# Per-type tables of a graph transformer: products on 32 rows, half-tile row scatters, and the final update as a staggered loop

## The edit

Products of the tables. `edge_w` now holds 32 columns a type, `unit(a, i)` picks 32 rows (two heads) and 16 edge types, and a tile still has 8 units a side of 512 columns each, but four of them (k and v of two units) lie on four different quarters of the rows. PSUM has three banks a side; to make room, h, q/k/v and the turned k and v share one bank (`node_ps`), and in the table stage `Update` uses one bank for its transposes and products. The loads of the types go ahead of where they are used (`load_types`): in the table stage behind the first four of a tile, for a later tile, and in layer 1 the Update takes the same registers.

Scatters. A piece is half a tile (16 edge types, 16 KB a row), in a ring of three buffers that runs on across tiles; POOL's q scatter stands after the first of the two.

Final stage. Each engine's loop now works on several groups in one turn, each step on another group, over NGP + 8 turns; the gathers have a ring of four, f_lin two banks. The semaphores of Update are shared between stages, and so all are cleared ahead of the final stage too.

```diff
-TP = 8
-TG = 4
+TP = 16
+RING = 3
+ROWS = 32
+UNITS = 8
+BANKS = 3
...
-    def by_type(pe, out, turned, w, k):
-
-        for b in range(2):
-            t = pe.value_load(block_t[0:1, 2 * k + b:2 * k + b + 1], min_val=0, max_val=NT - 1)
+    def load_types(pe, k):
+
+        return [pe.value_load(block_t[0:1, 2 * k + b:2 * k + b + 1], min_val=0, max_val=NT - 1) for b in range(2)]
+
+    def by_type(pe, out, turned, w, types):
+
+        for b, t in enumerate(types):
...
-        edge_w = sb(st, "edge_w", [P, 2, RT, HALF])
+        edge_w = sb(st, "edge_w", [P, 2, RT, ROWS])
-        piece = sb(st, "piece", [P, NPC, TP, 2 * D])
+        piece = sb(st, "piece", [P, RING, TP, 2 * D])
-        k_ps = ps(st, "k_ps", [P, 2, 512])
-        v_ps = ps(st, "v_ps", [P, 2, 512])
-        turn_ps = ps(st, "turn_ps", [P, 4, D])
-        qkv_ps = ps(st, "qkv_ps", [P, 512])
-        up = Update(st, "t", nd) if l else None
+        k_ps = ps(st, "k_ps", [P, BANKS, 512])
+        v_ps = ps(st, "v_ps", [P, BANKS, 512])
+        node_ps = ps(st, "node_ps", [P, 4, D])
+        up = Update(st, "t", nd, 2, True) if l else None
...
-            def half_of(a, g):
-                at = (a + g) % 2 * HALF
-                return slice(at, at + HALF)
+            def unit(a, i):
+
+                at = ((a + i // 2) % 2 + i % 2 * 2) * ROWS
+                return slice(at, at + ROWS), slice(i // 4 * (RT // 2), (i // 4 + 1) * (RT // 2))
...
-                    for q in range(NPC):
-                        pool.wait_ge(s_kc, (n * NPC + q + 1) * 2)
-                        pool.wait_ge(s_vc, (n * NPC + q + 1) * 2)
+                    for c in range(NPC):
+                        m = n * NPC + c
+                        pool.wait_ge(s_kc, (m + 1) * (UNITS // NPC))
+                        pool.wait_ge(s_vc, (m + 1) * (UNITS // NPC))
...
                 for n in range(NS):
                     ahead, j = n // GP + LEAD, n % GP
                     pe.wait_ge(s_kvc, n + 1)
-                    for g in range(RT // TG):
-                        if up and ahead < NGP and j == 1:
-                            if g == 2:
+                    for u in range(UNITS // 2):
+                        if u == 0 and n + 1 < NS:
+                            turn_h(pe, n + 1)
+                        if u == 1:
+                            if n + early < NS:
+                                types[n + early] = load_types(pe, n + early)
+                            if up and ahead < NGP and j == 1:
                                 up.turn(pe, ahead)
...
+                        if u == 2 and n + 1 < NS:
+                            multiply_h(pe, n + 1, types)
+                        if u == 3:
+                            if n + 1 < NS:
                                 turn_kv(pe, n + 1)
+                            if up and ahead < NGP and j == 1:
+                                up.multiply(pe, ahead, types)
...
+                        for i in (2 * u, 2 * u + 1):
+                            for a, (bank, s, s_copied) in enumerate(((k_ps, s_k, s_kc), (v_ps, s_v, s_vc))):
+                                rows, ts = unit(a, i)
+                                f = n * UNITS + i
+                                if f >= BANKS:
+                                    pe.wait_ge(s_copied, f - BANKS + 1)
+                                pe.matmul(bank[:, f % BANKS, :], kv_t[rows, n % 2, a, :],
+                                          edge_w[rows, a, ts, :].rearrange("p t o -> p (t o)"),
+                                          start=True, stop=True).then_inc(s, 1)
+
+            def fill(eng, copy, a, n, i, bank, s, s_copied):
+
+                rows, ts = unit(a, i)
+                m = n * NPC + i // (UNITS // NPC)
+                if i % (UNITS // NPC) == 0 and landed + 16 * (m // RING):
+                    eng.wait_ge(s_piece[m % RING], landed + 16 * (m // RING))
...
-        if l < L - 1:
-            clear([name for name in sems if name not in prep_sems | keep])
+        clear([name for name in sems if name not in prep_sems | keep])
...
+            for i in range(NGP + 6):
+                if 0 <= i - 5 < NGP:
+                    multiply_h(i - 5)
+                if 0 <= i - 1 < NGP:
+                    up.multiply(pe, i - 1, types)
+                if 0 <= i - 4 < NGP:
+                    turn_h(i - 4)
+                if i < NGP:
+                    up.turn(pe, i)
...
+                if i + 1 < NGP:
+                    load_group(i + 1)
...
-            for g in range(NGP):
-                up.normalise(dve, g)
-                if g >= 2:
-                    sums(g - 2)
-                up.gate(dve, g)
...
+            for i in range(NGP + 8):
+                if 0 <= i - 7 < NGP:
+                    invert(i - 7)
+                if 0 <= i - 3 < NGP:
+                    up.invert(dve, i - 3)
+                if 0 <= i - 4 < NGP:
+                    up.scale(dve, i - 4)
+                if 0 <= i - 2 < NGP:
+                    up.gate(dve, i - 2)
+                if i < NGP:
+                    up.normalise(dve, i)
+                if 0 <= i - 6 < NGP:
+                    sums(i - 6)
```

More of the change, by code:

```diff
@@ L131, in program @@
     prep = ExitStack()
-    keep = {*(f"t_piece{q}" for q in range(NPC)), "p3_gathered", "p3_info", "p3_x", "c_last", "c_x"}
-    keep |= {f"t_q{r}" for r in range(3)} | {f"{tag}_agg{b}" for tag in ("t", "f") for b in range(2)} | {"f_out"}
+    keep = {*(f"t_piece{r}" for r in range(RING)), "p3_gathered", "p3_info", "p3_x", "c_last", "c_x"}
+    keep |= {f"t_q{r}" for r in range(3)} | {f"{tag}_agg{b}" for tag in ("t", "f") for b in range(4)} | {"f_out"}
     keep |= {f"e_kv{b}{q}" for b in range(2) for q in range(4)}
@@ L816, in copy_kv @@
                 if n >= 2:
-                    act.wait_ge(s_k, (n - 1) * (RT // TG))
-                    act.wait_ge(s_v, (n - 1) * (RT // TG))
-                act.copy(kv_t[:, n % 2], turn_ps[:, 1:3, :]).then_inc(s_kvc, 1)
+                    act.wait_ge(s_k, (n - 1) * UNITS)
+                    act.wait_ge(s_v, (n - 1) * UNITS)
+                act.copy(kv_t[:, n % 2], node_ps[:, 0:2, :]).then_inc(s_kvc, 1)
             @block.tensor
             def _(pe):
+                types = {}
+                early = (LEAD + 1) * GP - 1 if up else 1
+                for k in range(early):
+                    types[k] = load_types(pe, k)
                 if up:
@@ L859, in fill @@
-            def fill(eng, copy, a, n, g, bank, s, s_copied):
-                q, rows = g // 2, half_of(a, g)
-                if g % 2 == 0 and landed + n:
-                    eng.wait_ge(s_piece[q], landed + 16 * n)
-                eng.wait_ge(s, n * (RT // TG) + g + 1)
-                copy(piece[:, q, :, a * D + rows.start:a * D + rows.stop],
-                     bank[:, g % 2, :].rearrange("p (t o) -> p t o", t=TP)).then_inc(s_copied, 1)
+                            pe.wait_ge(s_pri, u // 2 + 1)
@@ new lines, in fill @@
+            def fill(eng, copy, a, n, i, bank, s, s_copied):
[3 more added lines that the diff above has]
+                    eng.wait_ge(s_piece[m % RING], landed + 16 * (m // RING))
+                eng.wait_ge(s, n * UNITS + i + 1)
+                copy(piece[:, m % RING, :, a * D + rows.start:a * D + rows.stop],
+                     bank[:, (n * UNITS + i) % BANKS, :].rearrange("p (t o) -> p t o", o=ROWS)).then_inc(s_copied, 1)
@@ L910, in _ @@
                     ahead, j = n // GP + LEAD, n % GP
[L911 to L912 removed]
+                    for i in range(UNITS):
+                        fill(act, act.copy, 1, n, i, v_ps, s_v, s_vc)
                         if n + 1 < NS:
[L914 removed]
+                            if i == 1:
                                 copy_h(act, n + 1)
[L916 removed]
+                            if i == 3:
                                 copy_qkv(act, n + 1)
[L918 removed]
+                            if i == 5:
                                 copy_kv(act, n + 1)
[L920 to L921 removed]
+                        if up and ahead < NGP:
+                            if i == 2 and j == 1:
                                 up.copy_turned(act, ahead)
[L923 removed]
+                            if i == 7 and j == 1:
                                 up.squash(act, ahead)
[L925 to L927 removed]
+                            if i == 5 and j == 2:
+                                up.root(act, ahead)
+                        if up and i == 2 and j == 0 and LEAD < ahead <= NGP:
                             up.norm(act, ahead - 1)
```

212 lines of the change are left out of this document (92 added, 120 removed).

## What the kernel has to compute

```python
def gt_layer(x, ntype, etype, src, dst, Wk, Wq, Wv, Wa, Watt, Wmsg, pri, skip, g, b):
    k = typed_linear(x, ntype, Wk).reshape(n, H, HS)      # q and v alike
    kT = jnp.einsum('nhd,htdo->nhto', k, Watt)            # one row per node and edge type
    vT = jnp.einsum('nhd,htdo->nhto', v, Wmsg)
    kw = kT[src, :, etype]
    m = vT[src, :, etype]
    a = jnp.einsum('ehd,ehd->eh', kw, q[dst]) * pri[:, etype].T / SQRT_D
    att = edge_softmax(a, dst, n)
    hag = jax.ops.segment_sum((m * att[:, :, None]).reshape(-1, H * HS), dst, num_segments=n)
    h = jax.nn.silu(typed_linear(hag, ntype, Wa))
    alpha = jax.nn.sigmoid(skip[ntype])[:, None]
    h = h * alpha + x * (1.0 - alpha)
    return layernorm(h) * g + b
# two layers, then: layernorm(x + (h @ ff_w + ff_b))
```

## Baseline

| what | value |
|---|---|
| median of three runs | 8050.27 us |
| profiled execution: its time | 8052.19 us |
| its span | 8050.3 us |
| TensorE busy in the span | 4387.3 us (54%) |
| DVE, ACT, POOL busy | 3611.1, 1703.2, 4037.5 us |
| mean granted clock, share of full | 0.687 |
| bytes moved by DMA | 1224.41 MB, mean 152 GB/s |
| table stage of layer 0, of layer 1 | 697.7, 792.8 us |

### Its profile

The page is one execution under the profiler, slowest core; times in us unless marked ns, Lnnn a source line. Parts: engine busy times, 40 slices in busy tenths (PEclk is TensorE's granted clock), DMA queues, the critical chain, the costliest instruction groups (busy, mean ns, idle before and its releaser), DMA issues. The chain is left out here.

```text
span 8050.3 us, 77358 instructions
## 1 busy us (share of the span) xinstructions
PE 4387.3 (54%) x19359; PEld 3132.3 (39%) x19360; DVE 3611.1 (45%) x6709; ACT 1703.2 (21%) x4067; POOL 4037.5 (50%) x4128
## 2 busy tenths in 40 slices
PE   0138884555555555555368885555555555555434
PEld 0113324444444444444323333444444444444423
DVE  1224444444444444444544544444444444444444
ACT  0014441111111111111134442111111111111124
POOL 0543335555555555555334435555555555555453
PEclk9569996666666666666679997666666666666655
DMA  3147774444444444444346764444444444444410
GB/s 66 37 159 302 320 290 123 137 140 140 137 138 143 136 137 143 137 137 143 115 180 273 281 277 137 139 141 137 137 142 138 137 143 138 137 142 137 134 33 21
DMA packets 437457, 1224.41 MB, mean 152 GB/s; under 512 B 169857, under 2 KB 223109, under 8 KB 362224
## 3 DMA queue, kind: packets, MB, share of 16 engines
q0 software_dynamic: 233776, 852.10, 32.4%
q10 hardware_dynamic: 56448, 218.59, 7.2%
q1 hardware_dynamic: 147104, 152.21, 7.0%
HBM read 576.25 MB, written 718.61 MB: 161 GB/s over the span
## 5 line engine op out<-in xcount | busy, mean ns | idle before, releaser
L990 POOL DMA_INDIRECT kv_e<-table_d,row_s x1568 | 1509.0, 962 | 1192.6 <-issue 823.1
L990 POOL DMA_INDIRECT kv_e_<-table_d,row_s_ x1568 | 1507.1, 961 | 1191.5 <-issue 821.2
L1125 PE MATMUL qe_ps<-q_w,of_rank 128*128 (+1 forms) x3168 | 639.8, 356 | 774.3 <-issue 678.1
L1125 PE MATMUL qe_ps_<-q_w_,of_rank_ 128*128 (+1 forms) x3168 | 633.6, 354 | 723.8 <-issue 611.4
L1125 PEld LDWEIGHTS qe_ps<-q_w,of_rank 128*128 128x128 f32 x3168 | 542.3, 255 | 822.5 <-issue 821.8
L1125 PEld LDWEIGHTS qe_ps_<-q_w_,of_rank_ 128*128 128x128 f32 x3168 | 538.0, 253 | 766.9 <-issue 766.2
L1159 PE MATMUL sum_ps_<-pv_,to_rank_ 128*128 128x136 f32 x3136 | 607.1, 378 | 152.6 <-DVE pv_ L1077 152.6
L1159 PE MATMUL sum_ps<-pv,to_rank 128*128 128x136 f32 x3136 | 606.5, 377 | 152.6 <-DVE pv L1077 152.6
L1159 PEld LDWEIGHTS sum_ps_<-pv_,to_rank_ 128*128 128x128 f32 x3136 | 587.8, 282 | 180.9 <-issue 180.9
L1159 PEld LDWEIGHTS sum_ps<-pv,to_rank 128*128 128x128 f32 x3136 | 587.2, 282 | 180.9 <-issue 180.9
L1039 DVE TENSOR_TENSOR to_rank<-lane,local_c 128x512 f32<-128x512 f32 x396 | 255.5, 687 | 735.3 <-remote 680.0
(11 more groups left out here) (376 smaller groups left out, 6682.9 us busy)
## 6 DMA issues: line engine op xcount, KB each, us to landing
part_d<-sums ACTq DMA_DIRECT2D x98, 1088.0 KB
part_d<-sums_ ACTq DMA_DIRECT2D x98, 1088.0 KB
local_b<-local_d SPq DMA_DIRECT2D x100, 512.0 KB
local_b_<-local_d SPq DMA_DIRECT2D x100, 512.0 KB
kv_e<-table_d,row_s POOLq DMA_INDIRECT x1568
kv_e_<-table_d,row_s_ POOLq DMA_INDIRECT x1568
q_w<-q_d SPq DMA_DIRECT2D x100, 64.0 KB
q_w_<-q_d SPq DMA_DIRECT2D x100, 64.0 KB
```

The costliest lines, as they stand in the source:

```text
L990: pool.indirect_dma_start(out=kv_e[:, b, t, :], out_offset=None, in_=table_d, in_offset=bass.IndirectOffsetOnAxis(ap=row_s[:, b, t:t + 1], ...
L1125: last = pe.matmul(qe_ps[:, t * D:(t + 1) * D], of_rank[:, b, t, :], rows, start=True, stop=True)
```

## Measured

The kernel now needs 4.8% less time.

The changed kernel takes 7662.11 us, median of eight runs (7653.94 to 7675.94), against 8047.39 of the kernel before on the same chips (8042.53 to 8053.43): a ratio of 0.9522, 95% interval 0.9511 to 0.9532. Forecast were 7682 us and a range of 7590 to 7900. The profiled span went from 8050.3 to 7661.5 us.

| stretch | forecast gain, us | measured, us |
|---|---|---|
| up to the first gather of edge stage 0 (table stage of layer 0) | 123 | 138.4 |
| edge stage 0 | 0 | 0.8 |
| up to the first gather of edge stage 1 (merge, memset, table stage of layer 1) | 175 | 196.7 |
| edge stage 1 | 0 | 1.5 |
| last gather there to the first normalise of the final stage | -5 | -8.1 |

The account below looks back on a forecast made before the run. It took TensorE to bound the table stages and a chain the final stage. Gains of 123 (layer 0 tables), 173 (layer 1 tables), 2 (memset) and 72 (final stage) sum to 370: 8052 - 370 = 7682 us, range 7590 to 7900.

Parts of the forecast that it names:

- the table terms: Table stages: gains of 123 us in layer 0 (to 575) and 173 us in layer 1 (to 620).
- Four products side by side: Table stages: four 32-row products cost about one unit's 0.97 us, so products fall from 7.8 to 3.9 us a tile.
- The loads two a tile, 1.1 us: Table stages: register loads, median 560 ns, move behind the first four products, covered by the wait for a bank.
- The DMA becomes the bound: Table stages: engines need 8.3 us a tile, below the queue's 10.4 us for a full tile.
- Packets of 16 KB, no gain taken: Table-stage scatters: fixed cost per row would give 16 KB rows 2% more; no gain counted, 2% kept for the range.
- The queue's limit: Rival, table stages: queue holds no more than the best tile's 345 GB/s, 12.1 us a tile; 7898 us, chance 0.06.
- Ring and banks: Table stages: buffer taken 12 us against 15.6 for three pieces, no stall; copies on three banks set 6.0 us a tile.
- The clock: Rival, table stages: TensorE waiting for the queue drops to 1.2 GHz; 8026 us, or 7854 if half the time; chance 0.07.
- The period is that of the busiest engine, TensorE, 9.6 us: Final stage: staggered groups cut the period from 14.9 to 9.6 us, saving 95 us over 18 periods.
- No allowance for the first turns: Final stage: all 18 periods were counted at 9.6 us, saving 95; no extra time for the loop's first turns.
- Clearing, 5 us: Ahead of the final stage: clearing of semaphores, now there too, costs 5 us, between ends of nothing and 11.6.
- the first rival: Table stages: only two products overlap, a tile keeps 10.6 us, layer 0 607 us; total 7755 us, chance 0.12.

## Looking back

### Why the prediction came out as it did

The time came out 20 us under the forecast, inside the range. That it is so near is in part luck: the table terms gave 37 us more than forecast, the final stage with its clearing 21 less. The mechanism of the table stages held but for the sizes below; in the final stage the first turns were left out of the sum, and the period is close in size for a reason that did not hold. What the 32-row products and the earlier loads gave apart was not measured: no run keeps the 64-row products or the old place of the loads.

- **Four products side by side:** held. They start within 0.02 us. Missed in it: that TensorE's busy share would fall. Three banks break many fours into pairs, and a pair costs about what a four costs; the clock fell besides.
- **The loads two a tile, 1.1 us:** mis-sized. They take 0.90 us by median there instead of 0.56, with 0.15 behind each, some 2.1 us a tile. The 0.56 of the earlier trace rows is a median over all stages; in layer 0's table stage it was 0.73 before already. Whether the wait for the queue covers it all was not tried.
- **The DMA becomes the bound:** shown in layer 0 by half the bytes (558.9 to 442.8 us); in layer 1 it is the nearer of two limits. A full tile of 4.26 MB at the 415 GB/s of 600 to 612 us is 10.3 us, an estimate, where the forecast had 10.4.
- **Packets of 16 KB, no gain taken:** the mis-sized term. Leaving as one scatter of 16 KB rows instead of two of 8 KB is worth 12.2 us in layer 0 (2.2%) and 28.1 in layer 1. From first to last row scatter the forecast's gains make 691.0 - 123 = 568 and 787.8 - 173 = 615; with 8 KB rows the stages measure 571.1 and 625.4, without 558.9 and 597.3. These 40 us are more than the whole 37 by which the two table terms fell short.
- **The queue's limit:** the rate over the whole stage is 372 GB/s at a share of 0.90, and 415 at a share of 1.00. That refutes the rival with 345 GB/s. The rule of the Trainium skill that the prediction weighed ("DMA: Bandwidth & Descriptors", "Where 436 GB/s comes from", some 358 GB/s) disagrees with these rows too. The Trainium skill's "HBM Reference", section "Specifications (TRN2)", says that a core which streams alone measures well above its share, about 425 GB/s; these rows agree with that.
- **Ring and banks:** 11.5 us for a buffer against 12 forecast. The fills wait for landed pieces, as the prediction's signs had it, with the queue at 1.00 in such stretches as 600 to 612 us.
- **The clock:** 0.90 and 0.89 in the stages against 0.98 and 0.96 in the earlier trace rows. That rival went a small part of the way. What it cost was not measured apart.
- **The period is that of the busiest engine, TensorE, 9.6 us:** the step that failed in kind. Late periods are 9.1, close in size by luck: without the 3.9 us of loads they stay at 8.6 to 9.1. On the timeline a loop through f_lin, tanh and the copies is as long as TensorE's program; with that loop opened another took over at 9.9 us, and with both opened the mean is 9.25, so what sets the period is open in part. A staggered loop is a chain again wherever a result is used by an engine that stands earlier in the same turn.
- **No allowance for the first turns:** the step that cost the most. The gap of 38.6 us, 29.6 over the mean 9.0 of the other 17, took back a third of what the stage would have gained (59.5 of 89). The trace of before had its sign: 24 gathers in a row from 7738.47 to 7770.7, and a wait of ScalarE of 7.4 us called "remote" that ended 1.9 us after them (they had one pause, of 1.6 us). The change made that row 42 long and unbroken, by a ring of four groups.
- **Clearing, 5 us:** 8.1, of which 0.7 is the larger memset (1418 against 738 ns).
- **A sum of the first rival:** 57 tiles of 10.6 us are 604 us, not 607; no chance hangs on it.

### What to carry to other kernels

When a change moves a stage's bound to the DMA queue, halve the bytes and halve the product in two kernels: which stage shortens tells the bound, and busy shares do not (TensorE was 87% busy and not the limit in layer 0). Look first whether what was halved got shorter: here the clock fell with the columns, and half of them took 629 ns a pass instead of 687. When engines are staggered over groups, write down the loops through all their orders beside the busiest engine's work, and check which sets the period by leaving one term out. Give a row of software-issued gathers a wait that ties it to the progress of the engines it runs ahead of; one such wait took 23.7 us off the stage here, 0.3% of the time (0.5% by the ratios).

### What was not expected of the hardware

In the later part of an unbroken row of gathers on GpSimd the other engines' programs nearly stood. From 7428 us, 19 us into the row, TensorE's register instructions took mostly 0.7 us each instead of 0.02 to 0.30, and ScalarE did nothing for 20 us after its input was ready. ScalarE went on 2.7 and 3.0 us after rows of 42 and 23 gathers. With the wait that makes the rows 12 long (15.3 us) no wait of its tanh was over 6.4 us.

Why they stood is not shown. That what comes late are the instructions themselves is argued from the uniform 0.7 us. The Trainium skill's "Runtime: NRT & Kernel Launch", section "Instruction fetch mechanics", says that each sequencer fetches its program in 16 KiB blocks by a DMA of its own and that crossing a block is mostly hidden. The trace does not bear out that such a fetch was under way: between 7433 and 7466.2 us only the queue of the software DMAs moved packets (798, 1.29 MB), and the next packet of an instruction queue came at 7467.3, after ScalarE's tanh of 7466.26. With rows of 12, such a packet moved in the middle of a row (7437 to 7452 us). Whether a fetch stood waiting to be issued no row shows.
